# An attention and mixture kernel: triangle mask moved into the argument products, values from TensorE, state on column strips, query factor by DMA

## What was changed

- The triangle goes into contraction rows 64 to 127 of GROW (a mask, one version for each half of the queries) and MROW (an identity of 64). The product with `late` is left out of the loop's arguments, and the remaining product is split in two of 256 columns with 128 contraction rows. GROW is twice as large and is filled by four transfers of an image in place of two. The first block of the first image keeps its way (`args_direct`).
- Centred values are a product of the transposed context with a 128 x 128 matrix HHM (`value_products`), four a pair of blocks, in PS bank 5 (bank 2 for the first two images), and are copied out by ScalarE (by VectorE for the first two). `head_means` on VectorE and `centre` on GpSimd are gone.
- The state is made of eight products of 32 x 32 on column strips, so that what lies outside the blocks stays zero; KVS is a copy by ScalarE and not a masked multiplication by VectorE.
- From the second image on the query factor is spread by two broadcasting transfers (FB), and GpSimd, not VectorE, multiplies it; the first image keeps `factor` and VectorE's `qf`.
- GpSimd makes the new constants in the set-up (`value_matrix`, `indicator_rows`, `half_masks`).

```diff
--- before.py
+++ after.py
@@ -93,17 +93,20 @@
         B2R = sb("B2R", [P, EC, D])[:]
 
         MROW = sb("MROW", [P, 2, H, SEQ], BF16)
-        GROW = sb("GROW", [P, 2, 2, SEQ], BF16)
+        GROW = sb("GROW", [P, 2, 2, 2, SEQ], BF16)
+        MSK = sb("MSK", [P, 2, P])
+        INDX = sb("INDX", [P, HPC, P // 2])
         MHL = sb("MHL", [GH, 2, NS, SEQ], BF16)
         GHL = sb("GHL", [GH, 2, NS, SEQ], BF16)
         IND = sb("IND", [P, HPC])
-        REP = sb("REP", [P, GH, HD])
+        REP = sb("REP", [P, H, HD])
+        FB = sb("FB", [P, 2, DC, P])
+        HHM = sb("HHM", [P, HPC, HD])
         ident = sb("ident", [P, P])
         identb = sb("identb", [P, P], BF16)
         late = sb("late", [P, P], BF16)
         late_f = sb("late_f", [P, P])
         ones = sb("ones", [P, P])
-        blockmask = sb("blockmask", [P, HPC * HD])
         RP = sb("RP", [P, 2, HPC, HD + 1])
         RS4 = sb("RS4", [P, HPC])
         neghalf = sb("neghalf", [P, NC * H])
...
...
@@ -321,7 +327,7 @@
                 sp.dma_start(W2[q * HID:(q + 1) * HID], w2.rearrange("(p q) h d -> q h p d", q=2)[q]).then_inc(moe_in, 16)
 
             sp.wait_ge(rows_one, 1)
-            sp.wait_ge(rows_ind, 2)
+            sp.wait_ge(rows_ind, 4)
             for b in range(NB):
                 hb = slice(H * (b % GB), H * (b % GB) + H)
                 if b >= 2:
@@ -330,11 +336,20 @@
                     if b % GB == 0:
                         sp.wait_ge(split, 2 * NS * (b // GB) + 2 * a + 1)
                     sp.dma_start(MROW[a:a + 1, b % 2], MHL[hb, b // GB, a, :]).then_inc(rows_in[b % 2], 16)
-                if b == 1 or b == GB:
+                if b < 2 or b == GB:
                     sp.wait_ge(split, 2 * NS * (b // GB + 1))
-                for k in range(2 if b else 0):
+                for k in range(0 if b else 1, 2):
                     hk = slice(H * (b % GB) + HPC * k, H * (b % GB) + HPC * k + HPC)
-                    sp.dma_start(GROW[NS:KR, b % 2, k, :], GHL[hk, b // GB]).then_inc(rows_in[b % 2], 16)
+                    for w in range(2):
+                        sp.dma_start(GROW[NS:KR, b % 2, w, k, :], GHL[hk, b // GB]).then_inc(rows_in[b % 2], 16)
+                if b:
+                    sp.wait_ge(tok_rows, 3 * (b // GB) + 2)
+                    if b >= 3:
+                        sp.wait_ge(qf_sb, b - 1)
+                for k in range(DC if b else 0):
+                    hk = slice(H * (b % GB) + HPC * k, H * (b % GB) + HPC * k + HPC)
+                    sp.dma_start(FB[:, b % 2, k, :],
+                                 ROWS[hk, b // GB, 3, :].unsqueeze(1).to_broadcast([HPC, HD, P])).then_inc(f_in[b % 2], 16)
                 if b == GB - 1:
                     for k in range(EC):
                         for e in range(EPC):
@@ -356,22 +371,22 @@
 
         @block.gpsimd
         def _(pool):
-            def centre(b):
-                pool.wait_ge(v_mean, b + 1)
-                for c in range(NC):
-                    pool.tensor_tensor(VE[:, NC * b + c, :, 0:HD - 1],
-                                       CX[c][:, b].rearrange("p (h v) -> p h v", h=H)[:, :, 0:HD - 1],
-                                       VM[:, NC * b + c].unsqueeze(2).to_broadcast([P, H, HD - 1]),
-                                       ALU.subtract).then_inc(ve_sb, 1)
-
-            def head_mask():
-                bm = blockmask[:].rearrange("p (r v) -> p r v", r=HPC)
-
-                pool.affine_select(out=bm, in_=bm, compare_op=ALU.is_ge, fill=0.0, base=0,
-                                   pattern=[[-HD, HPC], [0, HD]], channel_multiplier=1).then_inc(const_step, 1)
-                pool.wait_ge(const_step, 3)
-                pool.affine_select(out=bm, in_=bm, compare_op=ALU.is_gt, fill=0.0, base=HD,
-                                   pattern=[[HD, HPC], [0, HD]], channel_multiplier=-1).then_inc(const_step, 1)
+            def value_matrix():
+
+                hm = HHM[:]
+                pool.memset(hm, -REF_A).then_inc(hh_step, 1)
+                pool.wait_ge(hh_step, 1)
+                pool.affine_select(out=hm, in_=hm, compare_op=ALU.is_gt, fill=HD ** -0.5, base=HD - 1,
+                                   pattern=[[HD, HPC], [0, HD]], channel_multiplier=-1).then_inc(hh_step, 1)
+                pool.wait_ge(hh_step, 2)
+                pool.affine_select(out=hm, in_=hm, compare_op=ALU.is_gt, fill=0.0, base=HD,
+                                   pattern=[[HD, HPC], [0, HD]], channel_multiplier=-1).then_inc(hh_step, 1)
+                pool.wait_ge(hh_step, 3)
+                pool.affine_select(out=hm, in_=hm, compare_op=ALU.is_ge, fill=0.0, base=0,
+                                   pattern=[[-HD, HPC], [0, HD]], channel_multiplier=1).then_inc(hh_step, 1)
+                pool.wait_ge(hh_step, 4)
+                pool.tensor_tensor(hm[:, :, 0:HD - 1], hm[:, :, 0:HD - 1],
+                                   ident[:].rearrange("p (r x) -> p r x", r=HPC)[:, :, 0:HD - 1], ALU.add).then_inc(hh_step, 1)
 
             def late_mask():
                 pool.memset(late_f[:], 0.0).then_inc(late_step, 1)
@@ -391,6 +406,29 @@
                 pool.wait_ge(ind_step, 2)
                 pool.affine_select(out=IND[:], in_=IND[:], compare_op=ALU.is_gt, fill=0.0, base=2 * NS,
                                    pattern=[[NS, HPC]], channel_multiplier=-1).then_inc(ind_step, 1)
+
+            def indicator_rows():
+
+                lo, hi = slice(0, P // 2), slice(P // 2, P)
+                pool.wait_ge(ind_step, 3)
+                pool.tensor_copy(INDX[lo], IND[lo].unsqueeze(2).to_broadcast([P // 2, HPC, P // 2])).then_inc(indx_sb, 1)
+                pool.wait_ge(indx_sb, 1)
+                pool.tensor_copy(INDX[hi], ident[hi, hi].unsqueeze(1).to_broadcast([P // 2, HPC, P // 2])).then_inc(indx_sb, 1)
+                pool.wait_ge(indx_sb, 2)
+
+            def half_masks():
+
+                pool.memset(MSK[:], 0.0).then_inc(msk_step, 1)
+                pool.wait_ge(msk_step, 1)
+                pool.affine_select(out=MSK[:], in_=MSK[:], compare_op=ALU.is_ge, fill=-1e30, base=-(P // 2),
+                                   pattern=[[P // 2, 2], [-1, P]], channel_multiplier=1).then_inc(msk_step, 1)
+                pool.wait_ge(msk_step, 2)
+                pool.wait_ge(rows_one, 1)
+                for u in range(2):
+                    for w in range(2):
+                        pool.tensor_copy(GROW[P // 2:P, u, w].rearrange("p k (c j) -> p (k c) j", c=NC),
+                                         MSK[P // 2:P, w].unsqueeze(1).to_broadcast([P // 2, 2 * NC, P])).then_inc(rows_low, 1)
+                        pool.wait_ge(rows_low, 2 * u + w + 1)
 
             def recon_matrix():
 
@@ -431,15 +469,15 @@
 
             pool.memset(ident[:], 1.0).then_inc(const_step, 1)
             pool.memset(ones[:], 1.0).then_inc(consts, 1)
-            pool.memset(blockmask[:], 1.0).then_inc(const_step, 1)
             pool.memset(neghalf[:], -0.5).then_inc(consts, 1)
-            pool.wait_ge(const_step, 2)
+            pool.wait_ge(const_step, 1)
             pool.affine_select(out=ident[:], in_=ident[:], compare_op=ALU.is_equal, fill=0.0, base=0,
                                pattern=[[-1, P]], channel_multiplier=1).then_inc(consts, 1)
             pool.wait_ge(consts, 3)
 
             pool.memset(VE[:, :, :, HD - 1:HD], 1.0).then_inc(ve_ones, 1)
             indicator()
+            indicator_rows()
             pool.memset(GROW[:], 1.0).then_inc(rows_one, 1)
             for b in range(NB):
 
@@ -450,21 +488,28 @@
                 pool.tensor_tensor(RS[:, t:t + NC], LV[:, t:t + NC], neghalf[:, 0:NC], ALU.pow).then_inc(ln_rs, 1)
                 if b == 1:
                     late_mask()
+                    value_matrix()
             pool.wait_ge(mu_in, 16)
             pool.tensor_tensor(MUQ, MU[:], MU[:], ALU.mult).then_inc(musq, 1)
-            head_mask()
+            half_masks()
             pool.wait_ge(mu_max, 1)
             pool.tensor_tensor(MUR[:], MUR[:], neghalf[:, 0:EC], ALU.pow).then_inc(mu_rs, 1)
             recon_matrix()
-            centre(0)
 
             def ev(b):
                 if b % GB == 0:
                     pool.wait_ge(rowsT_sb, 2 * (b // GB) + 1)
                 if b >= 2:
                     pool.wait_ge(kv_ps, b - 1)
+                pool.wait_ge(c_in[b], 16 * NC)
                 e = TT[:, 2, H * b:H * b + H].unsqueeze(2).to_broadcast([P, H, HD])
                 pool.tensor_tensor(EK[:, b % 2], CX[0][:, b].rearrange("p (h v) -> p h v", h=H), e, ALU.mult).then_inc(ek_sb, 1)
+
+            def qf(b):
+                pool.wait_ge(f_in[b % 2], 16 * DC * ((b + 1) // 2))
+                if b >= 2:
+                    pool.wait_ge(ho_ps, b - 1)
+                pool.tensor_tensor(QF[:, b % 2], QKT[:, NC * b + 1, 0:DC, :], FB[:, b % 2], ALU.mult).then_inc(qf_sb, 1)
 
             def head_rs(b):
 
@@ -485,25 +530,24 @@
 
 
             ev(0)
-            centre(1)
             ev(1)
 
```

(156 more changed lines are left out.)

## What the kernel has to compute

```python
def xattn(q, k, v, Wi_w, Wi_b, Wf_w, Wf_b, gn_w, gn_b):      # q: (8, 256, 256), k = v = context; 8 heads of 32
    gate_in = concatenate([q, k, v], -1)
    itilde = einsum('bsd,hd->bhs', gate_in, Wi_w) + Wi_b[None, :, None]
    ftilde = einsum('bsd,hd->bhs', gate_in, Wf_w) + Wf_b[None, :, None]
    csum = cumsum(log_sigmoid(ftilde), -1)
    Dtilde = where(tril, csum[..., :, None] - csum[..., None, :], -inf) + itilde[..., None, :]
    max_d = max(Dtilde, -1, keepdims=True)
    D = exp(Dtilde - max_d)
    Ctilde = einsum('bhid,bhjd->bhij', qh, kh) * D / TAU
    maxit = maximum(abs(sum(Ctilde, -1, keepdims=True)), exp(-max_d))
    x = einsum('bhij,bhjd->bhid', Ctilde, vh) / (maxit + 1e-6)
    return (x - mean(x)) / sqrt(var(x) + 1e-5) * gn_w + gn_b  # mean and variance over a head's 32 values
x = x + xattn(layernorm(x), ctx, ctx, ...)
# then a soft mixture of 16 experts with 16 slots each on layernorm(x), not touched by the change
x = x + ffn(layernorm(x), ...)
```

## Where the time went without the edit

| | before |
|---|---|
| median of 3 runs (lowest to highest), us | 188.35 (187.62 to 189.59) |
| profiled execution: its own time, us | 187.12 |
| profiled execution: span, us | 185.4 |
| granted TensorE clock, mean | 0.991 |
| busy share of the span: PE, DVE, ACT, POOL | 87%, 76%, 53%, 49% |
| chain that ended last: PE, DVE, issue, POOL, ACT | 44%, 27%, 9%, 6%, 5% |

### Its profile

The page is one execution under the profiler, slowest core; times in us unless marked ns, Lnnn a source line. Parts: engine busy times, 40 slices in busy tenths (PEclk is TensorE's granted clock), DMA queues, the critical chain, the costliest instruction groups (busy, mean ns, idle before and its releaser), DMA issues.

```text
span 185.4 us, 4278 instructions
## 1 busy us (share of the span) xinstructions
PE 161.4 (87%) x1555; PEld 120.2 (65%) x1555; DVE 140.0 (76%) x355; ACT 99.1 (53%) x243; POOL 91.0 (49%) x132
## 2 busy tenths in 40 slices
PE   6689799985999988869999967799799978699993
PEld 2356466662867656538678845689699857476681
DVE  5588899996899999999999887967825811364643
ACT  8743964378465554615576469778758742500000
POOL 5455538683146894798797981752314340000000
PEclk9999999999999999969999999999999999999999
DMA  4899870000010000000000900000000000003324
GB/s 128 254 304 327 173 136 8 5 8 2 23 31 16 12 2 9 0 5 4 0 4 0 222 8 0 4 0 0 0 4 0 2 0 4 0 4 113 113 70 156
DMA packets 14100, 9.95 MB, mean 54 GB/s; under 512 B 5480, under 2 KB 14064, under 8 KB 14080
## 3 DMA queue, kind: packets, MB, share of 16 engines
q1 hardware_dynamic: 14048, 9.68, 19.7%
q10 hardware_dynamic: 32, 0.01, 0.0%
HBM read 7.39 MB, written 2.10 MB: 51 GB/s over the span
## 4 chain that ended last, share of the span: by engine, by line
PE 44%; DVE 27%; issue 9%; POOL 6%; ACT 5%; SPq 3%; DMA 2%; ACTq 0%; POOLq 0%; DVEq 0%
PE PS L1091 8%; PE PS L997 6%; PE PS L1079 4%; PE PS L951 4%; POOL SM L473 3%; PE PS L862 3%; DVE NRM L1313 2%; PE PS L826 2%; PE PS L925 2%; PE PS L908 2%; PE PS L1062 2%; DMA X<-in_x 2%; DVE W L1283 2%; DVE VM L1123 2%; DVE SS L1354 2%
## 5 line engine op out<-in xcount | busy, mean ns | idle before, releaser
L473 POOL TENSOR_TENSOR SM<-SM,neghalf 128x16 f32<-128x16 f32 x8 | 23.5, 2937 | 9.4 <-DVE SM L1305 9.4
L951 PE MATMUL PS<-MU,QKT 128*128 128x256 f32 x64 | 15.3, 381 | 0.7 <-ACT QKT L634 0.6
L590 ACT ACTIVATE D<-PS 128x512 f32<-128x512 f32 x16 | 9.4, 596 | 11.6 <-PE PS L828 10.5
L862 PE MATMUL PS<-QKT 32*128 32x128 f32 x256 | 12.1, 305 | 3.8 <-DVE W L1283 2.0
L826 PE MATMUL PS<-late,identb 128*128 128x512 bf16 x30 | 11.7, 389 | 3.5 <-ACT W L590 2.1
L1091 PE MATMUL PS<-QKT,VE 128*128 128x256 f32 x64 | 14.6, 384 | 0.0
L513 POOL TENSOR_SCALAR QKT<-QKT,DR 128x256 f32<-128x256 f32 x16 | 7.5, 478 | 14.2 <-DVE DR L1363 14.1
L862 PEld LDWEIGHTS PS<-QKT 32*128 32x128 f32 x256 | 9.0, 193 | 8.4 <-DVE W L1283 2.9
L590 ACT ACTIVATE W<-PS 128x512 f32<-128x512 f32 x16 | 9.6, 599 | 8.9 <-PE PS L828 8.5
L1091 PEld LDWEIGHTS PS<-QKT,VE 128*128 128x128 f32 x64 | 11.9, 190 | 2.7 <-DVE QKT L1449 1.2
L951 PEld LDWEIGHTS PS<-MU,QKT 128*128 128x128 f32 x64 | 11.8, 190 | 2.6 <-issue 1.1
(11 more groups left out here) (186 smaller groups left out, 444.4 us busy)
## 6 DMA issues: line engine op xcount, KB each, us to landing
X<-in_x SPq DMA_DIRECT2D x8, 256.0 KB, 4.0
C<-in_ctx SPq DMA_DIRECT2D x16, 128.0 KB, 3.6
W<-in_L_ffn_w SPq DMA_DIRECT2D x4, 512.0 KB, 7.0
out<-QKT SPq DMA_DIRECT2D x7, 256.0 KB, 2.1
MROW<-MHL SPq DMA_DIRECT2D x24, 4.0 KB
MU<-in_L_ffn_mu SPq DMA_DIRECT2D x1, 256.0 KB, 5.9
B2R<-in_L_ffn_b SPq DMA_DIRECT2D x16, 16.0 KB, 1.7
out<-QKT SPq DMA_DIRECT2D x2, 128.0 KB, 1.8
```

Of the source, the lines that this page charges most:

```text
L473: pool.tensor_tensor(SM[:, u, 4], SM[:, u, 3], neghalf[:], ALU.pow).then_inc(gn_rs, 1)
L590: act.activation(DEC[b % 2][:, c, half:H:2, :], PS[:, arg_bank(v, half), :].rearrange("p (h i) -> p h i", h=HPC), ACT.Exp).then_inc(dec_sb, 1)
L862: mm = pe.matmul(PS[:, r, hh * P:(hh + 1) * P], QKT[rows, v, DC + hh, :], QKT[rows, v, hh, :], start=True, stop=True)
L951: mm = pe.matmul(PS[:, 1, c * ES:(c + 1) * ES], XNT[:, b % 2, k, c * P:(c + 1) * P], MU[:, k], start=(k == 0), stop=(k == DC - 1))
```

## A guess before measuring

The loop was taken as bound first by VectorE, then TensorE. About 4 us over eight images plus 2 us where VectorE alone was full made 6 us, counted as 5.5: 182.8 us, range 178.5 to 187.5.

## On the chip

The edit cost 8.7% of the run time.

The changed kernel takes 205.77 us (median of 4 runs, 203.89 to 210.19) where the kernel before takes 188.57: a ratio of 1.087, 95% interval 1.080 to 1.095. It is slower by 8.7%; predicted was 182.8 us.

The account below looks back on a forecast made before the run.

Parts of the forecast that it names:

- TensorE to set what is gained: In the loop, VectorE's limit falls by more than TensorE's, so TensorE determines the gain: about 4 us over eight images.
- The way to the other side: Loop: query factor behind GpSimd's power operation delays TensorE 0.8 us an image, set-up costs 1.5 more: 190 us; slower, 0.10.
- VectorE's relief: In the loop, VectorE loses head means, masked state copy and the factor's multiplication: 2.1 us an image where values are prepared.
- The triangle: In the loop, TensorE loses the triangle's product, 0.23 us four times an image.
- TensorE's terms: In the loop, TensorE loses 1.4 us (triangle, factor), gets 0.9 of value products: net 0.5 an image, 1.4 for the last two.
- The set-up: Before the loop: gains some 2.6 us of head sums, gives back 1.2 of copies and about as much for GpSimd's constants.

## Review

### Why the prediction was wrong

- **What the sum left out.** The prediction counted what VectorE and TensorE lose and get, and gave the transfers that replace the factor no price at all. That step failed. The main cause of the slowdown is the 14 broadcasting transfers of the factor, two an image: the first two issues behind each pair are held about 2.2 us each instead of 0.65, so that SP, which issues the argument rows, is held 9.2 us an image and not 3.4, and TensorE waits for the rows. With as many transfers of the same size reading row for row, the kernel took 194.3 us and not 205.8; with the factor made by TensorE and VectorE again, 186.5 to 194.1 us. The prediction also took TensorE to set what is gained; in the changed kernel TensorE waits for the rows instead.
- **What stood behind it in the queue.** The 16 small transfers of B2R (16 KB each, for the mixture) were harmless before, in a queue with gaps: TensorE waited for the rows 0.5 us in the whole kernel. In the full queue, directly behind two broadcasts, they held SP 12.4 us in the middle of the loop (7.9 where the stall was gone). With them moved behind the last image's rows and nothing else changed, the time was 196.2 us, 9.6 us less. The two parts overlap: these 9.6 us and the 11.5 us that reading row for row gave back are not to be added.
- **The clock.** TensorE ran at 0.99 of its clock before and at 0.59 from 60 to 80 us after. That followed from its waiting: without the factor's transfers the profiled execution had 0.997. It then added a cost of its own, as 16 products that take 0.57 us took 1.01 after a wait. How much of the 17 us that makes in all wasn't parted from the waits.
- **The way to the other side.** The prediction named GpSimd, with the factor's multiplication standing behind its power operation, and 190 us. It is there, as the second limit by the chain: with the stall gone and the rest kept, a round of GpSimd took 9.2 us in one image (7.1 and 9.6 in those beside it), and the time is 194.3 us. It wasn't the first limit. Its price of 0.8 us an image was near that round's 1.0: the loop took 8.2 us an image before (33.7 to 99.4 us, over eight). No run took GpSimd's multiplication away alone, so its own cost is read, not shown.
- **VectorE's relief** came: 140.0 us of work fell to 127.4. **The triangle** was priced rightly: 0.25 us for the two half products in the full pipe, where mask and product took 0.45. **TensorE's terms** don't add up to what was written: 0.5 us for six images and 1.4 for the last two are 5.8 us and not about 4.
- **The set-up** was said to come out about even, some 2.6 us of head sums against 1.2 us of copies and as much for GpSimd's constants. It became 3.2 us longer (first decay product at 36.92 us after 33.71). Three parts can be read. GpSimd makes the value matrix ahead of the third image's layer norm, which starts at 12.22 us after 10.63. TensorE's first value products and VectorE's copy of them stand ahead of the gates' rows: those start at 25.25 us after 23.16, and 1.6 of these 2.1 us are the first part carried on (GpSimd starts its last layer norm at 22.17 after 20.57). And then VectorE's operations are slower, beside GpSimd's copies of the mask. Behind them VectorE waits 0.62 us for TensorE and 1.05 for ScalarE where it hardly waited before, so that 1.1 us are lost there although the head sums (2.6 us) are gone.

The gate rows of before:

```profile
23.16 0.47 DVE L1165 SCALAR_TENSOR_TENSOR RES<-GT,JNK 32x256 f32<-32x256 f32 x1
23.66 0.68 DVE L1169 TENSOR_TENSOR_SCAN RES<-ones,RES 32x256 f32<-32x256 f32 x1
```

The same after, with GpSimd's copies beside them:

```profile
25.14 3.06 POOL L429 CAST GROW<-MSK 64x512 bf16<-64x512 f32 x4
```

```profile
25.25 0.77 DVE L1240 SCALAR_TENSOR_TENSOR RES<-GT,JNK 32x256 f32<-32x256 f32 x1
26.05 0.98 DVE L1244 TENSOR_TENSOR_SCAN RES<-ones,RES 32x256 f32<-32x256 f32 x1
```

"SBUF — State Buffer" of the Trainium skill (SBUF: two separate sides) says that GpSimd and VectorE, in operations of two SBUF inputs for one, take turns at a shared pair of ports, each holding it for a whole instruction. The trace goes with it, with 0.3 us more on each of these operations; no run tested it by itself.

- **What the rest of the change is worth** is 0.9% (0.4 to 1.4), where 5.5 us, or 3%, were forecast. With the factor made by TensorE and VectorE as before and B2R last, the kernel took 186.65 us against 188.06. By its profile (184.1 against 185.4 us) the set-up costs 3.2 us more and the rest gives 4.5 back: from 60 to 80 us VectorE is busy 17.9 us of 20 and not 19.4, and TensorE, which in that kernel trades the triangle (0.8 us an image) for the value products (0.9), is busy 19.6 and has 6.0 of 8.1 us an image in the chain.

### What to carry to other kernels

Price a transfer by what it does to the queue it stands in and to the transfers behind it, not by its bytes: read how long the issuing engine is held an image, and compare it with the loop's time, before work is moved to transfers. Small transfers that feed every step must not stand behind bulk ones; look for what else is in that queue once its gaps are gone. And when work moves off a full engine, count the round of the engine that gets it: with the stall gone, the chain went through a round of GpSimd of 9.2 us.

### What the runs showed that was not expected

- A transfer inside SBUF that broadcasts 4 rows of 512 bytes to 128 partitions was followed by held issues: behind a pair of them the next two took about 2.2 us each, against 0.65. Issues were held also when the broadcasts came from the other engine's queue. Copies of 128 rows to as many partitions, and broadcasts of 4 rows to 32 partitions, held nothing.
- The broadcasts of 1 KB vectors from HBM to 128 partitions in the set-up were issued in 0.43 to 0.47 us one behind the other, with no such stall, so broadcasting alone isn't it. What in these transfers takes the time wasn't found.
- The issue of a 4 or 6 KB transfer inside SBUF (0.65 us) holds the queue longer than that of a 128 KB load (0.47 us).
- With the broadcasts on ScalarE's queue, one 6 KB transfer of SP landed 4.48 us after its issue instead of 1.84, while two broadcasts were being issued.
